# Softmax weights turned by VectorE and moved by DMA, score matmuls on 64 rows, in a six-layer decoder on one core

## Chip, cores and metric

One of the cores of a Trainium2 chip runs the whole program. The metric is device time in microseconds (us) of that core. The engines are TensorE (PE; its weight loads are listed as PEld), VectorE (DVE), ScalarE (ACT), GpSimd (POOL) and SyncE (SP, which here only issues DMAs and waits).

## The reference

The input x is [16 batches, 128 tokens, 128 features], the context is [16, 120, 64]; all is float32. Four attention layers follow one another: a cross attention on the context (L0), an attention with its softmax over the tokens and a layer norm (L1), a decoder of six layers (L2), and a cross attention like the first (L3). Nearly all of the time is the decoder's; a layer of it does this to every batch, with 16 heads of 64 and a feed-forward part 512 wide (`src` is the context):

```python
def _mha(s, t, kv_w, q_w, o_w, o_b, mask):
    kv = s @ kv_w
    k, v = jnp.split(kv, 2, axis=-1)
    q = t @ q_w
    ...
    scores = jnp.einsum('bhqd,bhkd->bhqk', q, k) * D ** (-0.5)
    scores = jnp.where(mask[:, None] == 0, jnp.float32(-1000000000.0), scores)
    attn = jax.nn.softmax(scores, axis=-1)
    o = jnp.einsum('bhqk,bhkd->bhqd', attn, v)
    ...
    return o @ o_w + o_b
...
tn = _ln(t, norm_g, norm_b)
t = _mha(tn, tn, skv, sq, sow, sob, tgt_mask) + t
tn = _ln(t, norm_g, norm_b)
t = _mha(src, tn, ckv, cq, cow, cob, src_mask) + t
tn = _ln(t, pg, pb)
t = t + (jax.nn.relu(tn @ w1 + b1) @ w2 + b2)
```

## The kernel before

The front computes L0, L1 and products of the decoder's weights (the cross attention's key weights are multiplied into its query's, and its value weights into its output's, so that the context itself serves as keys and as values). Then the function `decoder` runs 96 units, one for each layer and batch. A unit is a 128x128 tile of the residual stream `t_all`; its 16 heads are handled in four groups of four.

The units are pipelined by hand. Each engine has a list of steps, its `body`, that is run for n = -1 to N + 1 (N = 96): in body n the layer norm, query, key and value of unit n + 1 are computed, the self attention (sa) of unit n, the cross attention (ca) of unit n - 1, and the feed-forward (ff) of unit n - 2. The order of the steps in a list is the order in which that engine issues them; semaphores (`need`, `held`) hold a step until its inputs are there and its buffers free. `run` (L823) puts the middle bodies into a loop.

The steps of one head group, with their lines. `sa_scores` (L993) multiplies queries with keys for a pair of heads at a time: the 128 rows of `qT` are two heads of 64, and `kT` is [128, pairs, 2, 128] with zeros where a head's rows meet the other head's keys, so one matmul with 256 columns gives both heads. `ca_scores` (L1003) does it in three passes with operands split into a high and a low part (`cqT_high`, `cqT_low`, `keys_high`, `keys_low`). VectorE adds the mask and takes the minimum (L1446), ScalarE takes the exponential and its sum (L1238), VectorE the sum's reciprocal (`over`, L1466), POOL multiplies it in (L1329). `sa_values` (L1015) and `ca_values` (L1037) turn the four 128x128 tiles of weights on PE, by a multiplication with the identity, into one bank of PSUM; `take_pT` copies that to SBUF (on ScalarE, L1220, or VectorE, L1412). `sa_outputs` (L1025) multiplies with the values, two heads at a time into the lower and the upper 64 partitions; `take_oT` copies the result; `sa_project` and `ca_project` (L1066) multiply with the output weights, and VectorE adds into `t_all` (L1488). The layer norms take VectorE statistics (L1424, L1428), POOL's reciprocal root (L1315, L1317), VectorE's centring (L1435), a turn on PE (L959) and ScalarE's gain and offset (L1229). The relu of the feed-forward is VectorE's (L1480), four instructions. SP loads the next layer's weights, in a loop over the layers (L867 to L888).

## Time and profile before

| | us |
|---|---|
| three runs | 2933.05, 2937.75, 2940.53 (median 2937.75) |
| profiled execution: span | 2934.2 |
| of it from the decoder's first matmul to the next layer's first | 2777.8 |
| one body in the middle of the decoder | 28.55 |

The profiled execution's time is recorded as its span, from the first instruction to the last; nothing else of its time stands in the profile. An execution in the middle of the decoder repeats every body with the same instructions, so a single window of a body's length shows what each engine does in it.

### The profile page before, as it was taken

Reading aid. Unit: us, or ns where it says so; the run is one execution under the profiler, and the core shown is the slowest. Engines: PE = TensorE matmul, PEld = TensorE weight load, DVE = VectorE, ACT = ScalarE, POOL = GpSimd, SP = SyncE. Lnnn points to the kernel's source line nnn. Section 1 sums busy time; section 2 is a strip of 40 time slices with the busy share of each in tenths; the row PEclk is TensorE's granted clock in tenths of the full one; section 3 lists DMA queues with packets and bytes.
Section 4 is the critical chain, followed back from the end, with each engine's and each line's share of the span. In section 5 each row is a group of like instructions: output and inputs, shape, how many; then the busy total and the mean of one; then the engine's idle time right before and its main releaser. Section 6 shows DMA issues by size and latency. Waiting matters only on the chain. (4 is left out here: it accounts for less than half of the span.)

```text
span 2934.2 us, 77376 instructions
## 1 busy us (share of the span) xinstructions
PE 2868.0 (98%) x22096; PEld 2345.2 (80%) x22096; DVE 2021.9 (69%) x9789; ACT 2124.2 (72%) x8121; POOL 1326.2 (45%) x2155
## 2 busy tenths in 40 slices
PE   7699999999999999999999999999999999999997
PEld 5578888888888888888888888888888888888876
DVE  4476767767676777767677776767777676767764
ACT  2377777777777777777777777777777777777773
POOL 2344444444444444444444444444444444444441
PEclk9899999999999999999999999999999999999997
DMA  6400000100000010000000000010000010000000
GB/s 151 108 2 0 0 0 0 37 16 0 0 0 0 21 31 0 0 0 0 21 31 0 0 0 0 0 42 11 0 0 0 0 37 16 0 0 0 0 0 15
DMA packets 55345, 39.60 MB, mean 13 GB/s; under 512 B 20140, under 2 KB 49940, under 8 KB 55316
## 3 DMA queue, kind: packets, MB, share of 16 engines
q1 hardware_dynamic: 55236, 38.75, 4.7%
q10 hardware_dynamic: 80, 0.49, 0.1%
q8 instruction: 15, 0.25, 0.0%
q14 instruction: 14, 0.11, 0.0%
HBM read 31.89 MB, written 1.05 MB: 11 GB/s over the span
## 5 line engine op out<-in xcount | busy, mean ns | idle before, releaser
L1329 POOL TENSOR_TENSOR L_c_probs<-L_c_probs,L_c_part 128x480 f32<-128x480 f32 x384 | 378.9, 987 | 590.3 <-DVE L_c_part L1466 590.3
L1238 ACT ACTIVATE L_probs<-L_masked,L_least 128x128 f32<-128x128 f32 x1536 | 597.8, 390 | 58.0 <-DVE L_least L1446 49.5
L1238 ACT ACTIVATE L_c_probs<-L_c_masked,L_c_least 128x120 f32<-128x120 f32 x1536 | 583.1, 385 | 3.2 <-DVE L_c_least L1446 3.1
L1329 POOL TENSOR_TENSOR L_probs<-L_probs,L_part 128x512 f32<-128x512 f32 x384 | 399.1, 1039 | 291.7 <-DVE L_part L1466 291.7
L999 PE MATMUL bank<-L_kT,L_qT 128*128 128x256 f32 x1536 | 413.0, 391 | 3.9 <-DVE L_least L1446 3.8
L1446 DVE CUSTOM_DVE_ANT_0 L_masked<-bank,L_sa_mask_now 128x128 f32<-128x128 f32 x1536 | 352.0, 283 | 85.9 <-PE bank L999 83.5
L1446 DVE CUSTOM_DVE_ANT_0 L_c_masked<-bank,L_ca_mask_now 128x120 f32<-128x120 f32 x1536 | 337.4, 274 | 78.1 <-PE bank L1011 75.1
L1412 DVE COPY L_kT<-bank 64x512 f32<-64x512 f32 x384 | 264.5, 689 | 151.2 <-PE bank L966 145.1
L999 PEld LDWEIGHTS bank<-L_kT,L_qT 128*128 128x128 f32 x1536 | 262.1, 190 | 66.7 <-issue 39.5
L1238 ACT ACTIVATION_READ_ACCUMULATOR L_c_probs<-L_c_masked,L_c_least 128x1 f32 x1536 | 293.7, 191 | 0.0
L1238 ACT ACTIVATION_READ_ACCUMULATOR L_probs<-L_masked,L_least 128x1 f32 x1536 | 287.0, 187 | 0.0
L1220 ACT ACTIVATE L_qT<-bank 128x512 f32<-128x512 f32 x192 | 114.6, 597 | 211.3 <-PE bank L966 197.8
L1033 PE MATMUL bank<-L_pT,L_v 128*64 128x128 f32 x3072 | 252.5, 285 | 0.3 <-ACT L_oT L1220 0.3
L1044 PEld LDWEIGHTS bank<-ident,L_c_probs 128*120 128x120 f32 x1536 | 163.3, 137 | 111.5 <-issue 109.7
L1056 PE MATMUL bank<-L_c_pT,L_ctx_vals 120*64 120x256 f32 x1536 | 246.6, 399 | 3.9 <-ACT L_c_pT L1220 2.1
L1011 PE MATMUL bank<-L_keys_high,L_cqT_high 128*128 128x240 f32 x768 | 248.1, 323 | 0.9 <-DVE L_c_least L1446 0.6
L1044 PE MATMUL bank<-ident,L_c_probs 128*120 128x128 f32 x1536 | 245.8, 283 | 0.2 <-POOL L_c_probs L1329 0.2
L1023 PE MATMUL bank<-ident,L_probs 128*128 128x128 f32 x1536 | 236.4, 277 | 1.6 <-ACT L_pT L1220 1.6
L1033 PEld LDWEIGHTS bank<-L_pT,L_v 128*64 128x64 f32 x3072 | 159.8, 136 | 76.4 <-issue 64.6
L966 PE MATMUL bank<-L_sa_tnT,L_wq 128*128 128x128 f32 x1536 | 213.7, 282 | 1.3 <-DVE L_kT L1412 0.7
L1011 PE MATMUL bank<-L_keys_high,L_cqT_low 128*128 128x240 f32 x768 | 211.2, 275 | 0.0
L1011 PE MATMUL bank<-L_keys_low,L_cqT_high 128*128 128x240 f32 x768 | 211.0, 275 | 0.0
(177 smaller groups left out, 6270.1 us busy)
## 6 DMA issues: line engine op xcount, KB each, us to landing
comb_q<-in_caqT SPq DMA_DIRECT2D x6, 512.0 KB, 4.9
comb_o<-in_L_xattn_ca_ow SPq DMA_DIRECT2D x6, 512.0 KB, 5.7
L_wk<-in_sa_k SPq DMA_DIRECT2D x6, 512.0 KB, 3.2
L_wq<-in_L_xattn_sa_q SPq DMA_DIRECT2D x6, 512.0 KB, 4.3
L_wv<-in_sa_v SPq DMA_DIRECT2D x6, 512.0 KB, 5.7
L_sa_wo<-in_L_xattn_sa_ow SPq DMA_DIRECT2D x6, 512.0 KB, 3.3
L_cq<-L_cq_all SPq DMA_DIRECT2D x6, 512.0 KB, 2.9
L_co<-L_co_all SPq DMA_DIRECT2D x6, 512.0 KB, 2.9
```

The lines of the kernel that those rows point to most:

```text
L966: last = nc.tensor.matmul(out[:, j * S:(j + 1) * S], weights[:, c * 128:(c + 1) * 128], rhs, start=True, stop=True)
L999: last = nc.tensor.matmul(sc_b[:, j * 2 * S:(j + 1) * 2 * S], qT[:, p, :], kT[:, p, :, :], start=True, stop=True)
L1011: last = nc.tensor.matmul(csc_b[:, j * 2 * SC:(j + 1) * 2 * SC], q[:, p, :], k[:, :, :], start=(i == 0), stop=(i == 2))
L1023: last = nc.tensor.transpose(pt_b[:, j * S:(j + 1) * S], probs[g % 2][:, j, :], ident[:, :])
L1033: last = nc.tensor.matmul(pv_b[half * D:(half + 1) * D, (j // 2) * S:(j // 2 + 1) * S], v[:, h * D:(h + 1) * D], pT[g % 2][:, j, :], start ...
L1044: last = nc.tensor.transpose(cpt_b[0:SC, j * S:(j + 1) * S], c_probs[g % 2][:, j, :], ident[:, :])
L1056: last = nc.tensor.matmul(cpv_b[half * D:(half + 1) * D, 0:2 * S], ctx_vals[:, :], pairs[:, :, half, :], start=True, stop=True)
L1220: need, lambda out, in_, scale=1.0: nc.scalar.activation(out, in_, ACT.Copy, scale=scale))
L1238: last = nc.scalar.activation(probs[g % 2][:, j, :], masked[g % 2][:, j, :], ACT.Exp, bias=least[:, h:h + 1], scale=-1.0, accum_out=total[ ...
L1329: nc.gpsimd.tensor_tensor(probs[g % 2][:, :, :], probs[g % 2][:, :, :], bcast(part[:, g * GH:(g + 1) * GH], [S, GH, w]), ALU.mult).then_in ...
L1412: return nc.vector.tensor_copy(out, in_)
L1446: last = nc.vector.tensor_tensor_reduce(out=masked[g % 2][:, j, :], in0=bank[:, j * w:(j + 1) * w], in1=mask[:, :], scale=1.0, scalar=3e38 ...
```

## The change

The weights are no longer turned on PE. VectorE transposes them in blocks of 32x32 (`turn_blocks`), in an order of columns that puts every fourth key into one block, and SP issues four DMAs per head group (`sa_move`, `ca_move`) from SBUF to SBUF that put the blocks of 32 keys on the partitions where PE wants them, 512 bytes a partition. The scores are four matmuls per group on 64 rows, one for each head, the even and the odd heads into two banks; the keys need no zeros and no high and low part. The relu goes to ScalarE; key, cross-attention query and value copies are whole and on ScalarE; more output copies and one query copy are on VectorE. The pipeline gets two bodies longer (n = -2 to N + 2): in body n the self attention's query, key and first scores are those of unit n, its outputs of unit n - 1, the cross attention those of n - 2, its last outputs and the feed-forward of n - 3. The next layer's weights are loaded in 18 DMAs, in halves, between the moves of the bodies at a layer's edge. The order of every engine's steps is new. Cut to its core:

```diff
-        qT, kT = buf("qT", [128, NP, S]), buf("kT", [128, NP, 2, S])
...
+        qT, kT = buf("qT", [128, NP, S]), buf("kT", [128, NP, S])
...
+        blocks = [buf(f"blocks{i}", [S, BLK, GH, 32]) for i in range(2)]
+        c_blocks = [buf(f"c_blocks{i}", [S, BLK, GH, 32]) for i in range(2)]
...
+                    def sa_move(g, k):
+                        need(blocks_ready[g], k)
+                        need(pv_done[(g - 2) % NG], k if g >= 2 else k - 1)
+                        for i in range(BLK):
+                            sp.dma_start(pT[g % 2][:, i, :, :], blocks[g % 2][32 * i:32 * i + 32, :, :, :]).then_inc(pT_in[g], 16)
...
+                    def ca_move(g, k):
+                        need(cblocks_ready[g], k)
+                        need(cpv_done[(g - 2) % NG], k if g >= 2 else k - 1)
+                        for i in range(BLK):
+                            sp.dma_start(c_pT[g % 2][0:SC, i, :, :], c_blocks[g % 2][32 * i:32 * i + SC // 4, :, :, :]).then_inc(cpT_in[g], 16)
...
-                    def sa_scores(g):
...
                         for j in range(2):
                             p = 2 * g + j
-                            last = nc.tensor.matmul(sc_b[:, j * 2 * S:(j + 1) * 2 * S], qT[:, p, :], kT[:, p, :, :],
-                                                    start=True, stop=True)
-                        last.then_inc(sc_done[g], 1)
...
-                    def ca_scores(g):
...
-                        for j in range(2):
-                            p = 2 * g + j
-                            parts = ((cqT_high, keys_high), (cqT_high, keys_low), (cqT_low, keys_high))
-                            for i, (q, k) in enumerate(parts):
-                                last = nc.tensor.matmul(csc_b[:, j * 2 * SC:(j + 1) * 2 * SC], q[:, p, :], k[:, :, :],
-                                                        start=(i == 0), stop=(i == 2))
-                        last.then_inc(csc_done[g], 1)
...
-                    def sa_values(g):
...
+                    def scores(bank, g, keys, queries, w, done):
...
+                            for e in range(2):
+                                rows = slice(e * D, (e + 1) * D)
+                                last = nc.tensor.matmul(bank[e][:, j * w:(j + 1) * w], queries[rows, p, :], keys(rows, p),
+                                                        start=True, stop=True)
+                        last.then_inc(done[g], 1)
...
+                    def sa_scores(g, k):
...
+                        scores(s_b, g, lambda rows, p: kT[rows, p, :], qT, S, sc_done)
...
+                    def ca_scores(g, k):
...
+                        scores(cs_b, g, lambda rows, p: keys_now[rows, :], cqT, SC, csc_done)
...
+                    def sa_outputs(g, k):
+                        wait(pe, pT_in[g], moved[k])
...
+                        free(pv_users, f"sa_outputs{g}")
                         for j in range(GH):
-                            last = nc.tensor.transpose(pt_b[:, j * S:(j + 1) * S], probs[g % 2][:, j, :], ident[:, :])
-                        last.then_inc(pt_done[g], 1)
...
-                        for j in range(GH):
...
+                            h, e = g * GH + j, j % 2
+                            last = nc.tensor.matmul(pv_b[e * D:(e + 1) * D, (j // 2) * S:(j // 2 + 1) * S],
+                                                    v[:, h * D:(h + 1) * D], pT[g % 2][:, :, j, :], start=True, stop=True)
                         last.then_inc(pv_done[g], 1)
...
-                def take_key(i, half):
...
-                    need(sc_done[2 * i + 1], qkv_now - 1)
-                    rows = slice(half * D, (half + 1) * D)
-                    copy(kT[rows, 4 * i:4 * i + 4, half, :], pj[i][rows, :].rearrange("p (c k) -> p c k", c=4)).then_inc(k_ready[i][half], 1)
...
+                def key_copy(i, k):
...
+                    copy(kT[:, 4 * i:4 * i + 4, :], pj[i][:, :].rearrange("p (c k) -> p c k", c=4)).then_inc(k_ready[i], 1)
...
+                    def relu_up(k):
...
+                        need(down_done, k - 1)
+                        for c in range(NF):
+                            last = nc.scalar.activation(hid[:, c, :], pj[0][:, c * S:(c + 1) * S], ACT.Relu, bias=b1[:, c:c + 1])
+                        last.then_inc(hid_ready, 1)
...
-                    def relu_up():
...
+                    def turn_blocks(probs, blocks, g, ready):
+                        nc.vector.transpose(blocks[g % 2][:, :, :, :],
+                                            probs[g % 2][:, :, :].rearrange("q h (c j) -> q j h c", j=BLK)).then_inc(ready[g], 1)
+                    def sa_blocks(g, k):
+                        held(probs_ready[g], k)
+                        landed = k if g >= 2 else k - 1
+                        hold(dve, pT_in[(g - 2) % NG], moved[landed])
+                        turn_blocks(probs, blocks, g, blocks_ready)
```

The order of PE's instructions, from the output projection of the cross attention to the feed-forward's turn, in the loop before (`bank` is a bank of PSUM; L1066 is the projection, L999 and L1011 scores, L966 the cross attention's query, L959 a layer norm's turn, L1023 the turn of weights):

```order
L1066 MATMUL bank<-L_co,L_c_oT 128x128 x8
L999 MATMUL bank<-L_kT,L_qT 128x256 x2
L966 MATMUL bank<-L_ca_tnT,L_cq 128x128 x8
L999 MATMUL bank<-L_kT,L_qT 128x256 x2
L959 MATMUL bank<-ident,L_ff_z 128x128
L1023 MATMUL bank<-ident,L_probs 128x128 x4
```

The same stretch after the change (L1187 is the projection, L1112 a projection by `project_T`, L1147 scores, L1171 the self attention's outputs, L1097 a layer norm's turn):

```order
L1187 MATMUL bank<-L_co,L_c_oT 128x128 x8
L1112 MATMUL bank<-L_sa_tnT,L_wk 128x128 x4
L1147 MATMUL bank<-L_keys_now,L_cqT 128x120 x4
L1171 MATMUL bank<-L_pT,L_v 64x128 x4
L1112 MATMUL bank<-L_sa_tnT,L_wq 128x128 x8
L1097 MATMUL bank<-ident,L_ff_z 128x128
L1171 MATMUL bank<-L_pT,L_v 64x128 x4
L1147 MATMUL bank<-L_kT,L_qT 128x128 x4
L1209 MATMUL bank<-L_ff_tnT,L_w 128x128 x4
```

Between the projection and the turn of `L_ff_z` there stood two score groups and the query; now a key group, a score group, an output group and the query of the self attention stand there. The turns of `L_probs` are gone.

VectorE's order in the same place, before (L1488 adds into `t_all`, L1424 and L1428 are the statistics, L1466 the reciprocal, L1446 the masks):

```order
L1488 TENSOR_TENSOR t_all<-bank,L_ca_tb 128x128
L1424 BN_STATS L_ff_stats<-t_all 128x6
L1428 BN_AGGR L_ff_mv<-L_ff_stats 128x2
L1466 RECIPROCAL L_part<-L_total 128x4
L1446 ISA L_masked,L_least<-bank,L_sa_mask_now 128x128
L1446 ISA L_least 128x1
```

After those come three more pairs of masks and then L1435, the centring of `L_ff_z`. After the change (L1645 adds, L1607 and L1611 are reciprocals, L1616 the new turns, L1552 and L1554 the statistics, L1571 the centring):

```order
L1645 TENSOR_TENSOR t_all<-bank,L_ca_tb 128x128
L1607 RECIPROCAL L_part<-L_total 128x4
L1616 STREAM_TRANSPOSE L_c_blocks<-L_c_probs 128x512
L1552 BN_STATS L_ff_stats<-t_all 128x6
L1554 BN_AGGR L_ff_mv<-L_ff_stats 128x2
L1616 STREAM_TRANSPOSE L_blocks<-L_probs 128x512
L1571 TENSOR_SCALAR L_ff_z<-t_all,L_ff_mv,L_ff_rstd 128x128
L1611 RECIPROCAL L_c_part<-L_c_total 128x4
```

A turn of the cross attention's weights now stands between the add and the statistics, and one of the self attention's in the place of the masks ahead of the centring.

SP's order before, the start of its loop over the layers (`ISA` and REGISTER_ALU rows are waits and counting):

```order
L867 ISA
L867 DMA L_wk<-in_sa_k 128x1024
L868 DMA L_wq<-in_L_xattn_sa_q 128x1024
L869 DMA L_wv<-in_sa_v 128x1024
L53 REGISTER_ALU
L872 DMA L_sa_wo<-in_L_xattn_sa_ow 128x8x128
L873 ISA
L873 DMA L_sa_ob<-in_L_xattn_sa_ob 128x128
```

And after, the loop over bodies between two layer edges (L997 is a move of the self attention, L1003 of the cross attention, x8 two groups):

```order
L997 DMA L_pT<-L_blocks 128x1x128 x8
L1003 DMA L_c_pT<-L_c_blocks 120x1x128 x4
L997 DMA L_pT<-L_blocks 128x1x128 x4
L1003 DMA L_c_pT<-L_c_blocks 120x1x128 x12
L997 DMA L_pT<-L_blocks 128x1x128 x4
L1065 REGISTER_ALU
L1065 COMPARE_AND_BRANCH
```

SP's loop before had nothing for a body to wait on but a layer's weights; now 32 DMAs stand in every body, one group behind the other.

## Rows read from the trace of the kernel before

**Rows 1.** The page, part 1: busy time, share of the span, instructions.
```profile
PE 2868.0 (98%) x22096; PEld 2345.2 (80%) x22096; DVE 2021.9 (69%) x9789; ACT 2124.2 (72%) x8121; POOL 1326.2 (45%) x2155
```

**Rows 2.** PE timeline, ca query groups: start us, length us, instruction, count.
```profile
1522.29 1.95 PE L966 MATMUL bank<-L_ca_tnT,L_cq 128*128 128x128 f32 x16
2835.59 1.95 PE L966 MATMUL bank<-L_ca_tnT,L_cq 128*128 128x128 f32 x16
```

**Rows 3.** Windows: window, length, busy us of PE, PEld, DVE, ACT, POOL, clock, DMA.
```profile
1500.00:1528.55 28.55, 28.55 (x225) 23.38 (x227) 20.28 (x102) 21.65 (x86) 13.47 (x22) 1.00 0.06 21
```

**Rows 4.** PE's timeline, the decoder's first row and the next layer's first.
```profile
115.99 0.44 PE L959 MATMUL bank<-ident,L_sa_z 128*128 128x128 f32 x1 [9.25 <-DVE L_sa_z L1435]
2893.81 0.66 PE L172 MATMUL bank<-ident,t_all 128*128 128x128 f32 x2 [2.10 <-PEq L78]
```

**Rows 5.** PE's timeline, 1527 to 1532 us, in the decoder's loop.
```profile
1527.46 1.03 PE L999 MATMUL bank<-L_kT,L_qT 128*128 128x256 f32 x4
1528.42 0.66 PE L1033 MATMUL bank<-L_pT,L_v 128*64 128x128 f32 x8
1529.01 0.66 PE L1023 MATMUL bank<-ident,L_probs 128*128 128x128 f32 x4
1529.42 0.36 PE L1011 MATMUL bank<-L_keys_high,L_cqT_high 128*128 128x240 f32 x1
...
1530.19 1.05 PE L1089 MATMUL bank<-L_w,L_hid 128*128 128x128 f32 x8
1531.08 0.60 PE L1023 MATMUL bank<-ident,L_probs 128*128 128x128 f32 x4
1531.61 0.66 PE L1033 MATMUL bank<-L_pT,L_v 128*64 128x128 f32 x8
```

**Rows 6.** PE's timeline in the last layer, from a 64-row matmul on.
```profile
2913.33 0.60 PE L180 MATMUL bank<-L_wv,ctxT 64*120 64x128 f32 x4
2913.86 0.70 PE L186 MATMUL bank<-L_xT,L_wq 128*128 128x256 f32 x2
```

**Rows 7.** Groups by line and form, VectorE, 1500 to 1797 us.
```profile
L1412 DVE COPY L_kT<-bank 64x512 f32<-64x512 f32 x42 | 28.9, 689 | 16.6 <-PE bank L966 15.9
...
L1480 DVE TENSOR_SCALAR L_hid<-bank,L_b 128x128 f32<-128x128 f32 x43 | 12.0, 338 | 0.0
...
L1412 DVE COPY L_oT<-bank 128x256 f32<-128x256 f32 x11 | 4.5, 413 | 0.0
```

**Rows 8.** Groups by line, POOL's normalising (from the page).
```profile
L1329 POOL TENSOR_TENSOR L_probs<-L_probs,L_part 128x512 f32<-128x512 f32 x384 | 399.1, 1039 | 291.7 <-DVE L_part L1466 291.7
```

**Rows 9.** Groups by line and form, ScalarE, 1500 to 1797 us.
```profile
L1238 ACT ACTIVATE L_probs<-L_masked,L_least 128x128 f32<-128x128 f32 x164 | 63.8, 390 | 5.9 <-DVE L_least L1446 5.0
...
L1220 ACT ACTIVATE L_qT<-bank 128x512 f32<-128x512 f32 x21 | 12.5, 597 | 21.4 <-PE bank L966 19.8
...
L1229 ACT ACTIVATE L_ff_tnT<-bank,L_pre_b,L_pre_g 128x128 f32<-128x128 f32 x10 | 4.6, 457 | 0.0
```

**Rows 10.** SP's timeline: two pairs of loads, and two loads inside the decoder.
```profile
62.79 1.77 SPq L465 DMA_DIRECT2D comb_k<-in_cakT  x2
64.60 1.74 SPq L465 DMA_DIRECT2D comb_v<-in_cavT  x2
...
618.32 0.39 SPq L884 DMA_DIRECT2D L_w<-in_L_xattn_ff_w  x1
618.79 0.46 SPq L885 DMA_DIRECT2D L_b<-in_L_xattn_ff_b  x1
```

**Rows 11.** DMA issues by line: engine, count, KB each, median us to landing.
```profile
comb_k<-in_cakT SPq DMA_DIRECT2D x12, 128.0 KB, 5.4
...
out_t<-t_all SPq DMA_DIRECT2D x8, 128.0 KB, 1.8
```

**Rows 12.** VectorE's timeline, from ca's add to ff's centring.
```profile
1521.88 0.29 DVE L1488 TENSOR_TENSOR t_all<-bank,L_ca_tb 128x128 f32 x1 [0.57 <-PE bank L1066]
...
1524.14 0.99 DVE L1435 TENSOR_SCALAR L_ff_z<-t_all,L_ff_mv,L_ff_rstd 128x128 f32 x1 [0.18 <-issue]
```

More of the change, by code:

```diff
@@ L39 @@
 GH = H // NG
+BLK = S // 32
+MOVED = 16 * BLK
 NF = FF // 128
@@ L806, in stages, with __init__ @@
[L806 to L826 removed]
+        class Weight:
+            def __init__(self, name, used):
+                self.ready, self.used = sem(f"weights_{name}"), used
@@ new lines, in live, with counters, counts @@
+        def live(n, k):
+            return not isinstance(n, int) or 0 <= n + k < N
+        def counters(eng):
+            return {k: eng.alloc_register(f"count{k}") for k in range(-4, 3)}
+        def counts(eng, registers, n):
+            for k, register in registers.items():
+                eng.reg_mov(register, n + (k + 1))
+            return registers
+        def run(eng, body):
+            for n in range(-2, 4):
+                body(n, {k: n + k + 1 for k in range(-4, 3)})
+            with eng.Fori(4, N - 2) as n:
+                body(n, counts(eng, counters(eng), n))
+            for n in range(N - 2, N + 3):
+                body(n, {k: n + k + 1 for k in range(-4, 3)})
@@ L834, in counted @@
         def counted(eng, at):
-            made = set()
+            made = {}
             def first(sem, k):
-                before = (sem.name, k) in made
-                made.add((sem.name, k))
+                before = made.get(sem.name, -9) >= k
+                made[sem.name] = max(made.get(sem.name, -9), k)
                 return not before
@@ L890, in landed, with row, col, half @@
-                def landed(sem, each, before, ready):
-                    hold(sp, sem, (before + 1) * 16 * each)
-                    sp.sem_inc(ready, B)
-                sp.sem_inc(w_qkv, B)
+                def row(src, l):
+                    return src[l:l + 1, :].to_broadcast([128, 128])
+                def col(src, l):
+                    return src[l:l + 1, :].rearrange("o (c p) -> p (o c)", p=128)
+                def half(i):
+                    return slice(i * 512, (i + 1) * 512)
@@ new lines, in load_b2, with landed @@
+                def load_b2(l):
+                    sp.dma_start(b2[:, :], row(a["L2_xattn_ff_b2"], l)).then_inc(loaded, 16)
+                issued = {"loads": 0}
+                def landed(*weights):
+                    sp.wait_ge(loaded, 16 * issued["loads"])
+                    for w in weights:
+                        sp.sem_inc(w.ready, B)
+                for w in (*w_q, *w_k, *w_v):
+                    sp.sem_inc(w.ready, B)
+                for i in range(2):
+                    load_cq(0, i)
@@ new lines, in ints @@
+                def ints(lo, hi):
+                    for n in range(lo, hi):
+                        body(n, {k: n + k + 1 for k in range(-4, 3)})
+                registers = counters(sp)
+                edges = [B * l for l in range(1, L)]
+                ints(-2, 4)
+                lo = 4
+                for edge in edges:
+                    with sp.Fori(lo, edge - 3) as n:
+                        body(n, counts(sp, registers, n))
+                    ints(edge - 3, edge + 5)
+                    lo = edge + 5
@@ L930, in _ @@
+                with sp.Fori(lo, N - 2) as n:
+                    body(n, counts(sp, registers, n))
+                ints(N - 2, N + 3)
+                sp.wait_ge(l3_in, l3_weights.COUNT)
             @block.tensor
@@ new lines, in ca_outputs @@
+                    def ca_outputs(g, k):
+                        wait(pe, cpT_in[g], moved[k])
+                        need(vals_set, k)
+                        free(cpv_users, f"ca_outputs{g}")
+                        pairs = c_pT[g % 2][0:SC, :, :, :].rearrange("k i (j e) c -> k e j i c", e=2)
+                        for e in range(2):
+                            last = nc.tensor.matmul(cpv_b[e * D:(e + 1) * D, 0:2 * S], ctx_vals[:, :],
+                                                    pairs[:, e], start=True, stop=True)
+                        last.then_inc(cpv_done[g], 1)
@@ new lines, in out_projection, with sa_project @@
+                    def out_projection(bank, oT, wo, done):
+                        for p in range(NP):
+                            last = nc.tensor.matmul(bank[:, 0:E], oT[:, p, :], wo[:, p, :], start=(p == 0), stop=(p == NP - 1))
+                        last.then_inc(done, 1)
+                    def sa_project(k):
+                        for ready in oT_ready:
+                            need(ready, k)
+                        need(w_so.ready, k)
+                        free(pj_users[0], "sa_project")
+                        out_projection(pj[0], oT, sa_wo, o_done)
@@ new lines, in body @@
+                    if live(n, -3):
+                        ca_project(-3)
+                    if live(n, 0):
+                        key(0, 0)
+                    if live(n, -2):
+                        ca_scores(2, -2)
+                    if live(n, -1):
+                        sa_outputs(1, -1)
+                    if live(n, 0):
+                        query(0, 0)
+                    if live(n, 0):
+                        query(1, 0)
+                    if live(n, -3):
+                        ff_turn(-3)
@@ L1162, in _ @@
+                    if live(n, -1):
+                        ca_turn(-1)
                 run(pe, body)
             def copies_out(need, copy):
[L1166 to L1173 removed]
```

1090 lines of the change are left out of this document (568 added, 522 removed).

## The prediction

> **What bounds the kernel now.** I read the page's busy shares first: TensorE is busy for 98% of the span [rows 1], VectorE and ScalarE for about seven tenths. An average can hide stages, so next comes a table by windows over one pass of the loop. A pass (a body) is recognisable by its 16-record group of the cross attention's query: one at 1522.29 us, one 1313.3 us later [rows 2], which is 46 bodies of 28.55 us. In a window of that length [rows 3] PE is busy for all 28.55 us at a granted clock of 1.00 (the higher of its two levels, 2.4 GHz), VectorE for 20.28, ScalarE for 21.65, POOL for 13.47. So within a body nothing is waited for but PE, and a body is as long as PE's instructions. The decoder's PE work begins at 115.99 and the layer behind it at 2893.81 [rows 4]: 2777.8 us = 95 x 28.55 + 65.6 for filling and emptying the pipeline; 156.4 us of the span lie outside and are not changed. The profiled span, 2934.2 us, is the execution's own time as far as it is recorded, and lies 3.5 us under the median of the runs; I make the sum against the span and add 3.5.
>
> **What PE loses.** Because PE is back to back, a group's price is the distance from its start to the next one's start [rows 5]. One self-attention score group (two 256-column matmuls): 1527.46 to 1528.42, 0.96 us. One cross-attention score group (six records): 1529.42 to 1530.19, 0.77. Four transposes: 0.41 and 0.53, mean 0.47. The change removes per body 4 x 0.96 + 4 x 0.77 + 8 x 0.47 = 10.68 us, and 17.87 stay.
>
> **What PE gains.** Eight score groups of four 64-row matmuls each, eight records a group. The body shows no such matmul, so I bound it. Below: the self-attention outputs, four matmuls on 64-column tiles whose pairs go to different parts of the array, take 1528.42 to 1529.01, 0.59 for eight records. In the middle: eight full-size records (1530.19 to 1531.08) take 0.89 [rows 5]. Above: 64-row matmuls of another layer [rows 6], four records in 0.53, so eight in 1.06. Eight groups give 4.7, 7.1 or 8.5, a body of 22.6, 25.0 or 26.4. I take 0.90 (7.2, 25.07): the ca score group's six records have 240 columns and cost 0.77, little more than full-size 128-column ones (0.11 each), so a record's distance looks set by loading 128 weight columns rather than by columns streamed. The new matmuls load 128 columns too; the 64-column pairs load half. The Trainium skill (TensorEngine Tiling (Array Packing), Key Properties) says that different tiles can execute loads and matmuls in parallel, by which a group would come near 0.59; the same section says that a change of tiling mode drains the engine, which speaks against this change. The 64-column groups already sit between full-size ones here without a visible drain, 0.59 against 0.89 [rows 5], so I give the drain no term.
>
> **The other engines.** VectorE loses eleven 512-column copies and subtractions (four of kT, two of c_pT, two of cqT_low, one each of pT, v, cqT_high), taken at kT's 0.689, and four relus at 0.338; it gains four output copies at 0.413 and one query copy at 0.689 [rows 7]: 20.28 - 7.58 - 1.35 + 1.65 + 0.69 = 13.7. Eight block turns of 128x512 come in. No row shows one. Below, a copy of that size on the same engine, 0.689; above, POOL's pass over it, 1.039 [rows 8]; 19.2 to 22.0 in a body, and I take the first, the same engine's. ScalarE loses six 512-column copies (three of pT, two of c_pT, one of qT; 0.597) and four output copies (by 0.413), gains four 512-column copies (two of kT, one each of v and cqT) and four relus, by the affine row of that size, 0.457 [rows 9]: 21.65 - 5.23 + 4.22 = 20.6. POOL loses one of two key products and stays under 13.5. All are below 25.4, so these moves cost nothing while PE covers them; an engine above 25.4 would set the body instead. VectorE has 3.4 to 6.2 us of cover, ScalarE 4.
>
> **The moves.** SP issues 32 DMAs a body. Its loads in the loop follow each other at 0.47 us (618.32 to 618.79) [rows 10], so 15.0 us of SP's queue. Above, a load of a pattern in small pieces, 1.74 to 1.77 for two, 0.905 apart (62.79 to 64.60 for two): 29.0, which is more than PE's body. I take 0.47, since the sources are whole rows of SBUF. A store from SBUF lands 1.8 us after its issue [rows 11], so one group's four land 3 x 0.47 + 1.8 = 3.2 us after their start. At layer edges 18 weight loads go through the same queue, 18 x 0.47 = 8.5 us, spread over some eight bodies with 10 us spare in each: hidden, but any move queued behind them waits up to 0.47 for each.
>
> **New waits.** An output group now needs scores, masks, exponentials, normalising, a turn and a move. For a group of the self attention the rows give 4 x 0.34 (masks, by the relu of that size) + 4 x 0.39 + 1.04 + 0.69 + 3.2 = 7.9 us [rows 7 to 11] and in-order engines add queueing. PE's order puts about 13 us of other work between the last score group and its outputs: enough, if queueing is under 5 us. The tight place is the feed-forward turn. Before, from the add at 1521.88 to the centring's end at 1525.13 there are 3.25 us [rows 12]. Now a block turn (0.69) stands between the add and the statistics, and POOL's normalising of group 3 (1.04) may stand ahead of the reciprocal root: 3.9 to 5.0 us. PE has between the ca projection and that turn a key group 0.89, a score group 0.90, an output group 0.59 and two queries 1.78 = 4.2. So PE stalls 0 to 0.8 per body; I take 0.35. Body: 25.07 + 0.35 = 25.4.
>
> **Sum.** The pipeline is two bodies deeper. These two hold a small part of a body's PE work each; I add 15 us (bounds 0 and 2 x 25.4). 156.4 + 65.6 + 15 + 95 x 25.4 = 2650; with 3.5, 2654 us.
>
> **Rivals.**
> A, pairs overlap. If two row halves run together as the column halves do, a group costs 0.59, a body 17.87 + 4.72 + 0.35 = 22.9: 2416 + 3 = 2419 us; partial overlap lies between that and 2654. For: the 0.59 of [rows 5]. Against: half as many weight columns there, and VectorE's 22.0 and ScalarE's 20.6 stand right behind.
> B, VectorE becomes the bound. The turn reads one element in four of a row at a time, where a copy reads neighbours. If that doubles a copy, 1.4 us, VectorE has 13.7 + 11.2 = 24.9 and with its waits about 26.5: 2755 + 3 = 2758 us. It decides above 1.46, (25.4 - 13.7)/8, even without waits. For: the layout in the diff. Against: the nearest rows, 0.69 and 1.04, both below 1.4; but both read neighbours. The Trainium skill (SBUF — State Buffer, Specifications (TRN2)) wants at least two hits in each 16-byte line for full bandwidth; the turn has one, and by that rule B is what happens. No row of this kernel bears on it.
> C, moves land late. If a move lands after 5.4 us rather than 1.8, as the small-piece loads do [rows 11], 3.6 us are added to the 7.9; with 3.5 us of queueing, 15 us stand against PE's 13 and it stalls about 2 us in a body: 27.4, 2840 + 3 = 2843 us.
> D, slower: SP's queue becomes the bound. At 0.905 an issue, a body takes 29.0: 156.4 + 65.6 + 15 + 95 x 29.0 = 2992 + 3 = 2995 us, 2% over before. It decides from 28.4/32 = 0.89 an issue. For: each move is 128 pieces of 512 bytes (120 for the cross attention). Against: loads in the loop at 0.47, and stores from SBUF.
> E, the gain isn't there: the moves land so late that PE stalls for 3 us more than in the forecast, a body of 28.4, and the time is that of before, near 2937.
>
> **How the numbers follow.** Forecast 0.38, A 0.27, B 0.12, C 0.10, D 0.10, E 0.03. The time given is the forecast's. D and E lie outside the range, its upper end just over C; below it takes in most of A: 2430 to 2850. The forecast's own range is 2600 (no stall, no longer fill, a group of 0.89) to 2775 (a group of 1.06). About 0.3% is what can be told from no change here: faster 0.86 (forecast, A, B, C, less 0.01), same 0.03, slower 0.11.
>
> **What would show it.** The distance from a score group's start to the next group's start in PE's timeline: 0.90, against 0.59 (A). The mean of the block turns: 0.69, against 1.4 (B). SP's issue durations and the landing of the moves: 0.47 and 1.8, against 0.9 (D) and 5.4 (C). PE's waits: only the feed-forward turn on VectorE; waits at the outputs on DMA would be C, on VectorE's masks B. The distance between two cross-attention queries: 25.4. Wrong it becomes if PE is busy for much less than the body, or if the clock falls in a body where PE waits.

## The result and the profile after

The changed kernel takes 3037.49 us (median of 4 runs, 3022.70 to 3043.19) against 2937.02 before (4 runs): a ratio of 1.033, 95% interval 1.031 to 1.0353. It is slower by 100 us, where 2654 us were forecast.

The page of the changed kernel, busy time and share of the span, stands beside [rows 1]:

```profile
PE 2602.3 (86%) x21328; PEld 2053.4 (68%) x21328; DVE 2130.1 (70%) x9594; ACT 1946.0 (64%) x7929; POOL 1241.2 (41%) x2058
```

PE's work fell from 2868 to 2602 us of busy time, and its share from 98% to 86%: PE is no longer the bound. A window about one body long, columns as in [rows 3]:

```profile
1629.60:1659.20 29.60, 25.91 (x210) 20.80 (x210) 20.43 (x91) 18.75 (x79) 12.28 (x21) 0.88 0.27 67
```

A body now takes 29.6 us in the mean of the 75 that begin between 500 and 2700 us (27.6 to 33.6, from one output projection of the cross attention to the next), where every body took 28.55 before. In the window's 29.6 us PE is busy for 25.91, some of it at a lower clock (0.88 in the mean); VectorE, ScalarE and POOL are all idle for over 9 us. The groups by line of the new turns, and the landing of the moves (KB each, median us from issue):

```profile
L1616 DVE STREAM_TRANSPOSE L_blocks<-L_probs 128x512 f32<-128x512 f32 x384 | 426.6, 1111 | 90.2 <-DMA L_pT<-L_blocks 73.6
...
L_pT<-L_blocks SPq DMA_DIRECT2D x1536, 64.0 KB, 2.2
L_c_pT<-L_c_blocks SPq DMA_DIRECT2D x1536, 60.0 KB, 2.3
```

A turn costs 1.11 us, not 0.69; the moves land about as fast as forecast, in 2.2 and 2.3 us. What binds is seen when one stretch is read on three engines. In what follows, sa 0 to sa 3 are the four head groups of the self attention and ca 0 to ca 3 those of the cross attention. First SP's timeline (start, length, what, how many), beside [rows 10]:

```profile
1611.49 3.63 SPq L1003 DMA_DIRECT2D L_c_pT<-L_c_blocks  x4
1615.23 2.51 SPq L997 DMA_DIRECT2D L_pT<-L_blocks  x4
1617.84 12.45 SPq L1003 DMA_DIRECT2D L_c_pT<-L_c_blocks  x12
1630.39 7.82 SPq L997 DMA_DIRECT2D L_pT<-L_blocks  x12
1642.20 3.63 SPq L1003 DMA_DIRECT2D L_c_pT<-L_c_blocks  x4
```

Four moves of the self attention take 2.51 us of SP, 0.63 each; four of the cross attention 3.63, 0.91 each. A body's 32 need 16 x 0.63 + 16 x 0.91 = 24.6 us of SP's queue alone. Behind the last row but one SP stands still from 1638.21 to 1642.20, 4.0 us; in the mean of the same bodies this wait is 2.4 us, so the stretch shown is a long one. PE in the same stretch:

```profile
1631.77 0.65 PE L1181 MATMUL bank<-L_c_pT,L_ctx_vals 120*64 120x256 f32 x4 [0.18 <-DMA L_c_pT<-L_c_blocks]
1634.52 1.12 PE L1171 MATMUL bank<-L_pT,L_v 128*64 128x128 f32 x8 [2.10 <-DMA L_pT<-L_blocks]
1635.57 1.21 PE L1147 MATMUL bank<-L_keys_now,L_cqT 64*128 64x120 f32 x8
1636.72 3.78 PE L1187 MATMUL bank<-L_co,L_c_oT 128*128 128x128 f32 x16
1640.29 1.51 PE L1112 MATMUL bank<-L_sa_tnT,L_wk 128*128 128x128 f32 x8
```

And VectorE, the turn of sa 0 first:

```profile
1625.60 1.10 DVE L1616 STREAM_TRANSPOSE L_blocks<-L_probs 128x512 f32<-128x512 f32 x1
...
1640.80 0.29 DVE L1645 TENSOR_TENSOR t_all<-bank,L_ca_tb 128x128 f32 x1 [2.96 <-PE bank L1187]
...
1641.09 1.09 DVE L1616 STREAM_TRANSPOSE L_c_blocks<-L_c_probs 128x512 f32<-128x512 f32 x1
```

This is a ring: each step waits for the one before it, and the first waits for the last of the body before. SP issues the moves of ca 0, sa 3, ca 1 to 3 and then sa 0 (1611.49 to 1632.9). Only when the last has landed can PE begin the outputs of sa 0, at 1634.52, after waiting 2.10 us; then come a score group and the cross attention's projection. VectorE's add waits 2.96 us for that projection, the turn of ca 0 stands behind the add, and SP's next ca 0 begins at 1642.20 when that turn is done. 23.03 us on SP and to the landing, 6.28 on PE, 1.40 on VectorE: 30.71 us, from 1611.49 to 1642.20. SP's part holds 24 of the 32 moves; sa 1 and sa 2 are issued while PE and VectorE close the ring. It also holds 1.1 us of waiting for the turn of ca 2, which stands on VectorE behind a copy of sa 3's outputs, and those waited 0.95 us for their own moves. Other work counts only where it enters this ring.

Last comes the clock (columns of [rows 3]): in the wait, in the 7 us behind it, and after that:

```profile
1631.80:1634.50 2.70, 0.62 (x4) 0.17 (x4) 1.73 (x14) 2.29 (x12) 1.54 (x4) 0.98 0.43 104
1634.50:1641.70 7.20, 7.18 (x40) 6.54 (x40) 2.97 (x13) 1.30 (x7) 2.18 (x5) 0.53 0.28 68
1641.70:1648.00 6.30, 6.30 (x68) 5.41 (x69) 5.73 (x25) 5.41 (x23) 2.76 (x4) 1.00 0.21 52
```

Behind the wait PE is busy without a gap, but at 0.53, near the lower of its two levels; then it is at 1.00 again. The projection takes 3.57 us to the next group's start, where the same 16 records take 1.89 at full clock. The four groups from 1634.52 to 1641.73 take 7.2 us for what costs 4.1 at full clock (0.55, 0.63, 1.89 and 0.99 in the kernel with whole rows, below). The first three of them lie in the ring, 5.77 us instead of 3.1: 2.7 us more here. This body is a bad one: over the 75 bodies the three take 4.67 us in the mean, 1.6 more than at full clock. The wait ahead of sa 0's outputs is 1.9 us or longer in 74 of them, yet in 13 the projection runs at full clock, and in 23 it takes over 3.5 us.

### The profile page after: what moved, and what is told of

It reads as the page before. It is cut to its first block and busy times, and to the rows that moved or that the text cites. A ratio compares the mean times of both kernels' runs of the same rounds, so it can differ in the third digit from the quotient of the medians.

```text
span 3041.4 us, 80736 instructions
## 1 busy us (share of the span) xinstructions
PE 2602.3 (86%) x21328; PEld 2053.4 (68%) x21328; DVE 2130.1 (70%) x9594; ACT 1946.0 (64%) x7929; POOL 1241.2 (41%) x2058
## 5 line engine op out<-in xcount | busy, mean ns | idle before, releaser
L1171 PE MATMUL bank<-L_pT,L_v 128*64 128x128 f32 x3072 | 274.1, 303 | 314.5 <-DMA L_pT<-L_blocks 314.5
L1616 DVE STREAM_TRANSPOSE L_blocks<-L_probs 128x512 f32<-128x512 f32 x384 | 426.6, 1111 | 90.2 <-DMA L_pT<-L_blocks 73.6
L1171 PEld LDWEIGHTS bank<-L_pT,L_v 128*64 128x64 f32 x3072 | 172.9, 144 | 428.1 <-DMA L_pT<-L_blocks 401.1
L1616 DVE STREAM_TRANSPOSE L_c_blocks<-L_c_probs 128x512 f32<-128x512 f32 x384 | 424.3, 1105 | 6.2 <-DMA L_c_pT<-L_c_blocks 2.9
L1187 PE MATMUL bank<-L_co,L_c_oT 128*128 128x128 f32 x1536 | 300.1, 375 | 0.8 <-issue 0.8
L1147 PE MATMUL bank<-L_keys_now,L_cqT 64*128 64x120 f32 x3072 | 298.7, 318 | 0.5 <-DVE L_c_least L1587 0.5
L1187 PEld LDWEIGHTS bank<-L_co,L_c_oT 128*128 128x128 f32 x1536 | 276.4, 278 | 17.5 <-issue 12.5
L1147 PEld LDWEIGHTS bank<-L_kT,L_qT 64*128 64x128 f32 x3072 | 202.5, 187 | 95.8 <-issue 94.6
L1147 PEld LDWEIGHTS bank<-L_keys_now,L_cqT 64*128 64x128 f32 x3072 | 222.8, 205 | 60.0 <-issue 25.8
L1147 PE MATMUL bank<-L_kT,L_qT 64*128 64x128 f32 x3072 | 257.0, 286 | 5.1 <-issue 3.0
L1112 PEld LDWEIGHTS bank<-L_ca_tnT,L_cq 128*128 128x128 f32 x1536 | 193.5, 191 | 82.9 <-issue 76.9
L1132 PE MATMUL bank<-L_wv,L_sa_tnT 128*128 128x512 f32 x384 | 212.7, 635 | 36.3 <-issue 36.3
```

Source lines behind the costliest of these rows:

```text
L1112: last = nc.tensor.matmul(out[:, j * S:(j + 1) * S], weights[:, c * 128:(c + 1) * 128], rhs, start=True, stop=True)
L1132: nc.tensor.matmul(pj[i][:, :], sa.tnT[:, :], wv[:, i * 512:(i + 1) * 512], start=True, stop=True).then_inc(v_done[i], 1)
L1147: last = nc.tensor.matmul(bank[e][:, j * w:(j + 1) * w], queries[rows, p, :], keys(rows, p), start=True, stop=True)
L1171: last = nc.tensor.matmul(pv_b[e * D:(e + 1) * D, (j // 2) * S:(j // 2 + 1) * S], v[:, h * D:(h + 1) * D], pT[g % 2][:, :, j, :], start=Tr ...
L1187: last = nc.tensor.matmul(bank[:, 0:E], oT[:, p, :], wo[:, p, :], start=(p == 0), stop=(p == NP - 1))
L1616: nc.vector.transpose(blocks[g % 2][:, :, :, :], probs[g % 2][:, :, :].rearrange("q h (c j) -> q j h c", j=BLK)).then_inc(ready[g], 1)
```

## Experiments

The theory: the ring through SP's queue sets the body; its largest piece is what SP needs to issue a move. Rivals: the transfers themselves bind, or VectorE with its dearer turns. Each time is that of one run where no number of runs stands beside it.

**Whole rows in the cross attention's moves** (e1). The cross attention has 120 keys; the changed kernel moves 30 partitions to 120. This moves all 128, of which the last 8 rows are zeros that nobody reads.

```diff
-                            sp.dma_start(c_pT[g % 2][0:SC, i, :, :], c_blocks[g % 2][32 * i:32 * i + SC // 4, :, :, :]).then_inc(cpT_in[g], 16)
+                            sp.dma_start(c_pT[g % 2][:, i, :, :], c_blocks[g % 2][32 * i:32 * i + 32, :, :, :]).then_inc(cpT_in[g], 16)
```

> The cross attention's moves carry all 128 keys' rows (the last 8 hold zeros and nobody reads them), so their DMAs have the shape of the self attention's. Theory, a ring through SP's queue: in the changed kernel a body lasts about 30 us because SP issues 16 self-attention moves at 0.63 us and 16 cross-attention moves at 0.91 us (24.6 us) and then waits about 4 us for the first cross-attention group, which waits for PE. If the cross-attention moves cost 0.63 too, the ring loses 16 x 0.28 = 4.5 us, the wait of the outputs on the moves goes and with it the low clock: a body of 24.5 to 26 us, 2570 to 2720 us. Rival 1, the moves' transfers or landings bind: 7% more bytes, no gain, 3000 us or more. Rival 2, VectorE with its 1.11 us turns binds: no gain, about 3037 us.

Measured 2609.62 us beside 2932.52 for the kernel before on the same chip. SP's and PE's timelines:

```profile
1630.37 2.49 SPq L1003 DMA_DIRECT2D L_c_pT<-L_c_blocks  x4
1632.96 2.49 SPq L997 DMA_DIRECT2D L_pT<-L_blocks  x4
```

```profile
1609.20 1.16 PE L1209 MATMUL bank<-L_ff_tnT,L_w 128*128 128x128 f32 x8
1610.29 0.71 PE L1147 MATMUL bank<-L_keys_now,L_cqT 64*128 64x120 f32 x8
1610.84 0.62 PE L1147 MATMUL bank<-L_kT,L_qT 64*128 64x128 f32 x8
1611.38 0.65 PE L1181 MATMUL bank<-L_c_pT,L_ctx_vals 120*64 120x256 f32 x4
1612.36 0.66 PE L1171 MATMUL bank<-L_pT,L_v 128*64 128x128 f32 x8 [0.32 <-DMA L_pT<-L_blocks]
...
1615.73 1.06 PE L1112 MATMUL bank<-L_sa_tnT,L_wk 128*128 128x128 f32 x8
1616.72 0.65 PE L1181 MATMUL bank<-L_c_pT,L_ctx_vals 120*64 120x256 f32 x4
...
1625.04 0.62 PE L1171 MATMUL bank<-L_pT,L_v 128*64 128x128 f32 x8
1625.59 0.71 PE L1147 MATMUL bank<-L_keys_now,L_cqT 64*128 64x120 f32 x8
1626.22 2.05 PE L1187 MATMUL bank<-L_co,L_c_oT 128*128 128x128 f32 x16
1628.11 1.06 PE L1112 MATMUL bank<-L_sa_tnT,L_wk 128*128 128x128 f32 x8
```

More bytes, and 0.62 us a move instead of 0.91: 4.6 us less in the ring, the wait of 2.10 us ahead of sa 0's outputs is gone (1625.04) and with it the low clock. 0.32 us of waiting on a move is left in this body of 24.7; the mean body is 25.0. Both rivals would have left the time at 3000 us or above. The same kernel with more runs (e12):

> The kernel with whole rows in the cross attention's moves, timed in rounds against the kernel before: 2600 to 2620 us, a ratio of 0.885 to 0.893.

2612.40 us (4 runs) against 2940.87, a ratio to it of 0.8882, interval 0.8865 to 0.8898. One slice in one line makes the slower kernel 11% faster than the one before.

**Every move on 120 rows** (e7), the opposite: the self attention's moves get the cross attention's form.

```diff
-                            sp.dma_start(pT[g % 2][:, i, :, :], blocks[g % 2][32 * i:32 * i + 32, :, :, :]).then_inc(pT_in[g], 16)
+                            sp.dma_start(pT[g % 2][0:SC, i, :, :], blocks[g % 2][32 * i:32 * i + SC // 4, :, :, :]).then_inc(pT_in[g], 16)
...
-                                                    v[:, h * D:(h + 1) * D], pT[g % 2][:, :, j, :], start=True, stop=True)
+                                                    v[0:SC, h * D:(h + 1) * D], pT[g % 2][0:SC, :, j, :], start=True, stop=True)
```

> The changed kernel with the self attention's moves cut to 120 rows too, the form of the cross attention's (the last 8 keys are left out of the self attention's outputs, so the outputs are other numbers). Theory, a ring through SP's queue: a move of 120 rows costs SP 0.91 us whatever it moves, so SP issues for 32 x 0.91 = 29.1 us a body, and the ring gains 8 x 0.28 = 2.2 us: a body of 31.5 to 34 us, 3230 to 3470 us. Rival 1: it is the cross attention's moves that are slow for another reason (their neighbours, their place in a body): self-attention moves stay at 0.63, about 3037 us. Rival 2, transferred bytes bind: 6% fewer bytes, faster than 3037 us.

Measured 3346.49 us. The self attention's moves take the price of the cross attention's, so that the price hangs on the form of the move and not on its place:

```profile
1703.91 3.61 SPq L997 DMA_DIRECT2D L_pT<-L_blocks  x4
```

**Every move on 112 rows** (e13) asks whether a number of rows that 16 engines can share evenly is enough. The matmuls of the outputs read these 112 rows alone (not shown).

```diff
-                            sp.dma_start(pT[g % 2][:, i, :, :], blocks[g % 2][32 * i:32 * i + 32, :, :, :]).then_inc(pT_in[g], 16)
+                            sp.dma_start(pT[g % 2][0:112, i, :, :], blocks[g % 2][32 * i:32 * i + 28, :, :, :]).then_inc(pT_in[g], 16)
...
-                            sp.dma_start(c_pT[g % 2][0:SC, i, :, :], c_blocks[g % 2][32 * i:32 * i + SC // 4, :, :, :]).then_inc(cpT_in[g], 16)
+                            sp.dma_start(c_pT[g % 2][0:112, i, :, :], c_blocks[g % 2][32 * i:32 * i + 28, :, :, :]).then_inc(cpT_in[g], 16)
...
```

> All moves cut to 112 rows (28 partitions of the blocks), for the self attention and the cross attention; the last keys are left out of both, so the outputs are other numbers. It asks what made 120 rows cost SP 0.91 us and 128 rows 0.63. Theory: the number of rows has to divide by the 16 engines that share a move (112 = 16 x 7, 128 = 16 x 8, 120 doesn't): 0.55 to 0.63 us, SP issues for 18 to 20 us a body, the ring is gone, 2590 to 2630 us. Rival: only a full set of 128 rows, or of 32 partitions, is cheap: about 0.85 to 0.9 us, 3250 to 3350 us as with 120 rows.

Measured 3194.78 us; 0.84 us a move:

```profile
1695.13 3.37 SPq L997 DMA_DIRECT2D L_pT<-L_blocks  x4
```

The time is under the rival's range, but the issue has about the rival's price. Of the three, only the whole 128 rows are cheap: 112 at 0.84, 120 at 0.91, 128 at 0.63. The theory falls as it was put, with the rows written as the number to divide; a theory by the number of parts does not fall. The semaphore updates kept in the traces show in how many parts a move ends. After a group of 128-row moves the last landing gives 16 updates close together. With 120 rows it gives 15, and each move has one more update that comes by itself, about 0.8 us ahead of its landing; with 112 rows it gives 14, and again one by itself. So a move of 112 rows did not end in 16 parts. 16, 15 and 14 are the largest numbers up to 16 that divide the rows on both sides, 128 and 32, 120 and 30, 112 and 28. Whether SP's extra 0.2 to 0.3 us go with the update that comes by itself, with the number of parts or with a row count that is no power of two is open: no run separates them. The four kernels order as the ring has it, by SP's issue time a body: 19.9 us gives 2610, 24.6 gives 3037, 27.0 gives 3195, 29 gives 3346.

**The turn ahead of the add** (e2) cuts the ring in another place.

```diff
+                    if live(n, -2):
+                        ca_blocks(0, -2)
                     if live(n, -3):
                         ca_add(-3)
                     if live(n, -1):
                         sa_over(3, -1)
-                    if live(n, -2):
-                        ca_blocks(0, -2)
```

> VectorE turns group 0 of the cross attention before it adds the cross attention's output, not behind the add. Theory, a ring through SP's queue: the first cross-attention move then no longer waits for PE's projection, SP's wait of 4 us goes, and SP's own 24.6 us are left, about 25.5 to 27 us a body: 2660 to 2800 us. Rival 1, the transfers or landings bind: the outputs wait as before, about 3000 us. Rival 2, VectorE binds: the same work in another order, about 3037 us.

Measured 2940.21 us: 97 less, not 240 to 380. Rows show where the rest stayed. SP's wait ahead of ca 0 is 0.41 us now, but two others have come:

```profile
1617.78 3.64 SPq L1003 DMA_DIRECT2D L_c_pT<-L_c_blocks  x4
1622.85 2.51 SPq L997 DMA_DIRECT2D L_pT<-L_blocks  x4
1627.39 11.00 SPq L1003 DMA_DIRECT2D L_c_pT<-L_c_blocks  x12
```

From 1621.42 SP waits 1.43 us for sa 3: the reciprocal of that group still stands behind the add, and POOL's normalising and the turn behind it. From 1625.36 it waits 2.03 for ca 1, whose turn stands behind four masks at 1625.41 to 1626.26. In the mean body these two are 0.5 and 1.6 us. The outputs of sa 0 still wait 1.99 us, and the projection behind them still loses to the clock: 3.15 us in the mean, where 1.89 is full clock. The edit took one edge out of the ring, and the next one closed it.

**Both edits** (e3, the two diffs of e1 and e2 together) asks whether anything of the ring is left once rows are whole.

> Whole rows in the cross attention's moves, and VectorE's turn of group 0 ahead of the add. Theory, a ring through SP's queue: with whole rows alone the ring is shorter than PE's own instructions (about 24.1 us a body, and 24.7 was measured), so the second edit has nothing left to take away: 2590 to 2620 us, within 1% of whole rows alone. Rival: the ring still sets the body and each remedy counts by itself, about 2510 us (the 97 us that the second edit gave alone).

Measured 2642.47 us (4 runs), a ratio of 0.8996, interval 0.8979 to 0.9013: 1.2% slower than whole rows alone (e12). Neither case was right. With the ring gone the edit has nothing to take and puts the turn (1.1 us) ahead of the add, whose chain ends at the feed-forward's turn:

```profile
1605.98 0.33 PE L1097 MATMUL bank<-ident,L_ff_z 128*128 128x128 f32 x1 [1.16 <-DVE L_ff_z L1571]
```

This wait is the one that the prediction named as the tight place; in the kernel with whole rows alone it is about 0.2 us (the query's 16 records take 2.06 us to the turn instead of 1.89).

**Filling the wait** (e5): ten matmuls more on PE ahead of the outputs of sa 0, into columns that nobody reads.

```diff
                     def sa_outputs(g, k):
+                        free(pv_users, f"sa_outputs{g}")
+                        for _ in range(10 if g == 0 else 0):
+                            nc.tensor.matmul(pv_b[:, 256:384], ident[:, :], ident[:, :], start=True, stop=True)
                         wait(pe, pT_in[g], moved[k])
...
-                        free(pv_users, f"sa_outputs{g}")
```

> PE runs ten more matmuls with the identity (about 2.2 us, into columns that nobody reads) ahead of the outputs of group 0 of the self attention, where it waits 2.1 us for a move and then works at a granted clock of 0.53 for 7 us. Theory, the clock falls because PE stood idle: the wait is filled, the clock stays at 1.00, the projection takes 1.8 instead of 3.3 to 3.8 us, and since it stands in the ring a body loses about 3 us although work was added: 2720 to 2800 us. Rival, the low clock belongs to the mix of tile shapes or to the transfers, not to the idle time: the clock still falls and the time stays at 3037 us or rises by up to 200 us.

Measured 2939.78 us: 98 less with 2.4 us of work added to each body. PE's timeline:

```profile
1607.10 2.50 PE L1168 MATMUL bank<-ident 128*128 128x128 f32 x20
1609.53 0.66 PE L1173 MATMUL bank<-L_pT,L_v 128*64 128x128 f32 x8
1610.12 0.71 PE L1147 MATMUL bank<-L_keys_now,L_cqT 64*128 64x120 f32 x8
1610.76 2.05 PE L1189 MATMUL bank<-L_co,L_c_oT 128*128 128x128 f32 x16
1612.64 1.06 PE L1112 MATMUL bank<-L_sa_tnT,L_wk 128*128 128x128 f32 x8
```

The projection is at 1.88 us again, and so it is in all 77 bodies between 500 and 2700 us. So the low clock came from PE standing idle, not from the tile shapes or the transfers, which are all still there. The size was off: a mean body fell by 1.1 us (29.6 to 28.5) and not by 3. The 3 us were read from a bad body, where the mean loss in the ring is 1.6 us; and the ten matmuls hold the outputs of sa 0 until 0.4 us after their move has landed in the mean, which is work put into the ring.

**Turns that read neighbours** (e4). The keys of a turn come in runs of 32 instead of every fourth.

```diff
-                                            probs[g % 2][:, :, :].rearrange("q h (c j) -> q j h c", j=BLK)).then_inc(ready[g], 1)
+                                            probs[g % 2][:, :, :].rearrange("q h (j c) -> q j h c", j=BLK)).then_inc(ready[g], 1)
```

> The turn reads 32 neighbouring keys at a time instead of every fourth (the keys then stand in another order than the values, so the outputs are other numbers; every instruction, wait and byte count is the same). If the step of four elements is what makes a turn cost 1.11 us, it falls to about 0.7. Theory, a ring through SP's queue: a turn stands in the ring once or twice, so a body loses at most 0.8 us: 2960 to 3037 us. Rival 2, VectorE binds: a body loses 8 x 0.4 = 3.3 us, about 2720 us. If the turn stays at 1.1 us, the step is not the reason and the time stays.

Measured 2878.59 us. A turn takes 0.70:

```profile
L1616 DVE STREAM_TRANSPOSE L_blocks<-L_probs 128x512 f32<-128x512 f32 x43 | 30.5, 708 | 9.9 <-POOL L_probs L1468 5.4 <-DMA L_pT<-L_blocks 4.4
```

The step of four elements is the whole difference between 1.11 and a plain copy of that size, 0.69 [rows 7]. The time fell by 159 us, between the theory's 77 at most and the rival's 317: the wait of sa 0's outputs is shorter (1.50 us instead of 2.10 in a single body). Over the 79 bodies between 500 and 2700 us the stretch from sa 0's outputs to the projection's end takes 3.79 us in the mean instead of 4.67. So 0.9 of the 1.7 us that a mean body lost is the clock again; the rest was not taken apart. On top of whole rows (e8, the diffs of e1 and e4 together) this was asked once more:

> Whole rows in the cross attention's moves, and turns that read neighbouring keys (0.70 instead of 1.11 us; the keys stand in another order than the values, so the outputs are other numbers). Theory: with the ring gone PE's instructions set the body, and VectorE, busy for 82% of the span, has cover: within 1.5% of whole rows alone, 2570 to 2620 us. Rival, VectorE's 1.11 us turns bind by now: a body loses up to 3.3 us, down to 2300 us.

2565.10 us, 1.7% below whole rows alone, just under what the theory allowed and far from 2300: VectorE does not bind, since 3.3 us off its turns took 0.5 off a mean body. The next version, also with whole rows, has the cheap turn for the self attention and leaves nothing out (e11; ScalarE's key copy and POOL's mask copy put the keys in the turn's order):

```diff
-                    copy(kT[:, 4 * i:4 * i + 4, :], pj[i][:, :].rearrange("p (c k) -> p c k", c=4)).then_inc(k_ready[i], 1)
+                    copy(kT[:, 4 * i:4 * i + 4, :].rearrange("p c (j r) -> p c j r", j=BLK),
+                         pj[i][:, :].rearrange("p (c r j) -> p c j r", c=4, j=BLK)).then_inc(k_ready[i], 1)
...
-                        turn_blocks(probs, blocks, g, blocks_ready)
+                        turn_blocks(probs, blocks, g, blocks_ready, "j c")
...
```

> On top of whole rows, the self attention's keys are put into the turn's order by ScalarE's key copy and its mask by POOL's mask copy, so that its turns read neighbours (0.70 us instead of 1.11). A version that might be the fastest. Theory: PE's instructions set the body, a little is left in waits of the outputs and of the feed-forward's turn: 2570 to 2615 us, if ScalarE's copy with a step stays under 0.9 us. Rival: the strided key copy costs ScalarE what VectorE saves, or delays the scores: 2615 to 2680 us.

2607.70 us (4 runs), a ratio of 0.8865, interval 0.8849 to 0.8881: not to be told from whole rows (0.8865 to 0.8898), as the theory had it. ScalarE's copy of the keys takes 0.60 us, as it did without the step.

**Score groups** (e6, e9), both on top of whole rows. In e6 a group runs its two even heads, then its two odd ones:

```diff
-                        for j in range(2):
-                            p = 2 * g + j
-                            for e in range(2):
+                        for e in range(2):
+                            for j in range(2):
+                                p = 2 * g + j
```

> On top of whole rows, each score group runs its two even heads and then its two odd heads, instead of taking turns; the same matmuls, banks and waits. Theory: a group costs 0.55 to 0.64 us because neighbouring matmuls use the two halves of the array at the same time; in succession on one half they don't overlap, except one in the middle, and a group costs 0.75 to 0.9 us, eight of them 1.3 to 2.5 us more a body: 2700 to 2850 us. Rival: 64-row matmuls are cheap by themselves (half the weight rows to load): the group stays at 0.55 to 0.64 and the time at 2610 us.

2611.54 us; the groups still take 0.54 to 0.65. That spoke for the rival, but the expectation was badly worked: the second of two matmuls on one half could still run beside the first on the other. No row shows that by itself. So e9 keeps all four on one half:

```diff
-                                rows = slice(e * D, (e + 1) * D)
+                                rows = slice(0, D)
```

> On top of whole rows, all four matmuls of a score group read rows 0 to 63 of queries and keys, the same half of the array (the odd heads' scores are left out, the even heads' are taken twice, so the outputs are other numbers); shapes, counts and banks stay. Two even heads and then two odd ones had changed nearly nothing, since with two in succession on one half the next two still run beside the second of them and the next group. Theory, halves overlap: with one half alone nothing can run side by side and a group costs about 0.85 to 1.06 us, eight of them 2 to 4 us more a body: 2780 to 2980 us. Rival, a 64-row matmul is cheap by itself: the group stays at 0.55 to 0.64 us and the time at 2610 us.

2807.74 us. The same stretch as in the timeline of whole rows:

```profile
1604.50 1.15 PE L1147 MATMUL bank<-L_keys_now,L_cqT 64*128 64x120 f32 x8
1605.49 1.06 PE L1147 MATMUL bank<-L_kT,L_qT 64*128 64x128 f32 x8
1606.48 0.65 PE L1181 MATMUL bank<-L_c_pT,L_ctx_vals 120*64 120x256 f32 x4
```

0.99 us a group, and up to 1.09 elsewhere, where both halves take 0.54 to 0.64. The same four matmuls cost 1.7 to 1.8 times as much on one half: the two halves overlap.

## Why the prediction was wrong

**The step that failed** is "The moves": an issue was taken at 0.47 us and the queue's 15.0 us were called hidden under PE's 25.4. It cost 0.63 and 0.91, 24.6 us in all. Rival D had the upper bound about right (0.905), but wanted the queue alone to reach 28.4 us. It doesn't; it binds at 24.6 because it is one piece of a ring. That is the second half of the failure, in "New waits": chains were laid against PE's work one at a time (7.9 us against 13), and the moves that stand ahead in SP's queue were left to "queueing under 5 us". Sa 0's blocks were turned at 1626.7, SP reached them at 1630.39. And what SP waits for in turn, the turn behind the add behind the projection, was read in the order for what it does to the feed-forward's turn, not for what it does to SP. That D's 2995 us lie near the measured 3037 is in part luck: SP's queue did not issue for 29.0 us but for 24.6, and waited for most of the rest (2.4 us for ca 0 and 1.1 for ca 2 in a mean body).

**The clock** was named as what would make the prediction wrong, and had no price. It took 2.7 us of the ring in the body shown and 1.6 in the mean.

**Score groups**: 0.90 was taken; 0.54 to 0.64 measured. Rival A's mechanism holds (e9), and its lower bound of 0.59 was about right. That the Trainium skill (TensorEngine Tiling (Array Packing), Key Properties) lets tiles work in parallel agrees. The Trainium skill (TensorEngine Tiling (Array Packing), Key Properties) also has a drain at a change of tiling mode, which got no term, and these rows fit it: in the kernel with whole rows, eight records take 0.98 to 0.99 us with one change of shape beside them and 1.09 between two score groups (1609.20 to 1610.29), against 0.89 in [rows 5]. So PE's other work came to about 19 us and not 17.87: of 24.7 in that kernel the eight groups take 4.7, and the waits, with a gap of 0.4 at the loop's turn, 0.9.

**The turn**: 1.11 us, above the bound of 1.04, since both rows that bounded it read neighbours. Rival B's reason was right: by e4 the step makes it, and it makes a turn 1.6 times as dear. The Trainium skill (SBUF — State Buffer, Specifications (TRN2)) wants two hits in a 16-byte line for full bandwidth, and these runs agree (1.11 us with one element used of each 16 bytes, 0.70 with all four). B itself did not come; VectorE is busy for 20.4 of 29.6 us.

**The landing**: 2.2 us against 1.8; rival C's 5.4 did not come. ScalarE, POOL and the number of bytes stayed hidden, as forecast. The feed-forward's turn waited hardly at all.

With the moves at 0.62 us each the forecast's other terms nearly cancel (a body of 24.7 instead of 25.4: scores 2.5 us cheaper, the rest and the waits 1.8 dearer), and the measured 2612 lies near 2654; that is luck in two terms and no sign that each was right. Two figures of the prediction are off by its own rows, without effect: ScalarE's cover is 4.8 us and not 4, and the upper end of the forecast's own range is 2777 and not 2775.

## What to carry to other kernels

Price a DMA's issue by its own form (how many partitions, from where) and add all of a body's issues up as the busy time of one more in-order engine. Then follow the rings: whenever a queue waits for an engine that waits for that queue, the sum around the ring is the period, however idle each member looks. A wait of PE can cost more than its length, since what follows it may run at the lower clock; read that cost over many bodies, not in one.

## What the hardware showed beyond that

SP needed 0.63 us to issue a move of 128 rows of 512 bytes from 32 partitions, 0.91 for 120 rows from 30 and 0.84 for 112 rows from 28: moving 7% more bytes made a move 31% cheaper to issue. At their last landing these moves gave 16, 15 and 14 semaphore updates. After 2.1 us of waiting PE's granted clock was 0.53 for 7.2 us of gapless work; after the 0.95 us wait at 1618.4 it stayed at 1.00. A wait of about 2 us did not always bring the fall: behind it the projection was at full clock in 13 of 75 bodies.
